# GAT layer: the sums turned and kept one tile later, and no memset behind a gather

## What was changed

In the GAT loop the call that writes a memset of 70 half-precision columns behind each gather goes, and with it the memset's own semaphore wait. TensorE's `turn_sums` and VectorE's `keep_sums` get a lag of 7 tiles in place of 6. ScalarE's exponential of the rescaling factors comes with slot 6 in place of 5, GpSimd's merging 18 tiles behind the gathers in place of 17, and the tail raises the factors of both last batches.

```diff
--- before.py
+++ after.py
@@ -308,7 +308,6 @@
     k.twice = k.w["twice"]
     k.att1 = k.sb("att1", [F, HEADS1])
     k.pause = k.fb[:, 0:PAUSE // 2].bitcast(FP16)
-    k.breath = k.wide[:, 0, 512:512 + PAUSE // 8].bitcast(FP16)
     one, two = k.soft1, k.soft2
     k.att_loads = [(columns[:, :], ins["columns"])]
     k.late_loads = [(early_matrices, ins["early_matrices"]),
@@ -2001,7 +2000,7 @@
 
 
 
-    MERGED, FRONT = 17, 64
+    MERGED, FRONT = 18, 64
 
     def __init__(self, k, st, ring):
         self.k, self.a, self.heads, self.ring = k, k.soft2, HEADS2, ring
@@ -2156,7 +2155,7 @@
             self.lower(dve, t.rounds, t.slot // BATCH)
 
     def beside_copy(self, act, t):
-        part = self.at_slot(t, 5)
+        part = self.at_slot(t, 6)
         if part:
             self.raise_factors(act, *part)
 
@@ -2167,7 +2166,8 @@
         return [(last - 1, 1), (last, 0)]
 
     def tail_raise(self, act):
-        self.raise_factors(act, *self.ends()[1])
+        for g, half in self.ends():
+            self.raise_factors(act, g, half)
 
     def tail_spreads(self, pe):
         for n, (g, half) in enumerate(self.ends()):
@@ -2296,7 +2296,6 @@
                         for j in range(SUB):
                             if n < k.tiles:
                                 gather_rows(k, pool, table, rows(t), rows_loaded, t, j)
-                                rest(k, pool, paused, t, j, k.breath)
                             fold.beside_gathers(pool, n, at, j)
                     pool.wait_ge(fold.rows_added, k.tiles)
                 else:
@@ -2385,7 +2384,7 @@
                     pe.transpose(turned_bank(t), k.tile_rows[t.two][:, :],
                                  k.ident[0:cells, 0:cells]).then_inc(sums_turned, 1)
                 if gat:
-                    over_tiles(pe, k.tiles, [(3, scores), (1, features), (6, turn_sums), (4, turn_top), (4, turn),
+                    over_tiles(pe, k.tiles, [(3, scores), (1, features), (7, turn_sums), (4, turn_top), (4, turn),
                                              (5, sums)], head=2, ring=ring)
                     fold.tail_spreads(pe)
                 else:
@@ -2496,7 +2495,7 @@
                                         "p (z c) -> p z c", z=heads)[:, :, 0:WIN]).then_inc(kept, 1)
                     fold.behind_keeping(dve, t)
                 if gat:
-                    over_tiles(dve, k.tiles, [(3, tops), (0, onehots), (6, keep_sums), (1, leaky),
+                    over_tiles(dve, k.tiles, [(3, tops), (0, onehots), (7, keep_sums), (1, leaky),
                                               (4, best_of_nodes), (4, edge_weights)], head=3, ring=ring)
                     fold.tail_takes(dve, kept)
                 else:
```

## The computation

```python
xl = (h @ Wl + bl).reshape(n, H, D)          # n = 3125, H = 2, D = 128
xr = (h @ Wr + br).reshape(n, H, D)
e = leaky_relu(xl[src] + xr[dst], 0.2)
alpha = einsum('ehd,hd->eh', e, att)
m = segment_max(alpha, dst); a = exp(alpha - m[dst]); z = segment_sum(a, dst)
msg = xl[src] * (a / (z[dst] + 1e-16))[..., None]
out = segment_sum(msg, dst, n).mean(axis=1)
return x + out + h @ res_W + bias
```

## The kernel as it stood

| | |
|---|---|
| time, median of 3 runs | 4629.5 us (4627.71 to 4633.75) |
| profiled execution, its own time | 4631.93 us |
| profiled execution, span | 4630.2 us |
| mean granted TensorE clock | 0.878 |
| TensorE busy | 4005.5 us (87%) |
| GpSimd busy | 3362.7 us (73%) |
| VectorE busy | 2892.2 us (62%) |
| ScalarE busy | 1776.8 us (38%) |
| first gather of the GAT loop | 1978.31 us |
| last memset behind one of its gathers | 3175.93 us |

### Its profile

How to read it: one execution, slowest core, us unless ns; L and a number is a source line. 1 busy time by engine, 2 the same in 40 slices (tenths; PEclk the granted TensorE clock), 3 DMA queues, 4 the chain that set the end, 5 groups by cost and what they waited for, 6 DMA issues and landing times. The chain is left out here.

```text
span 4630.2 us, 92081 instructions
## 1 busy us (share of the span) xinstructions
PE 4005.5 (87%) x22818; PEld 2247.5 (49%) x22818; DVE 2892.2 (62%) x8482; ACT 1776.8 (38%) x4516; POOL 3362.7 (73%) x5174
## 2 busy tenths in 40 slices
PE   3997948889998888589998898997799999999977
PEld 1333534455554554444444444444456666666652
DVE  7996043333333333666666666665688888888859
ACT  3774033444444444433333333332322222222217
POOL 0123248888888888388888888885488888888862
PEclk8998967776767777689899999988899999999999
DMA  2222612222222222243333333331466666666650
GB/s 84 81 81 84 206 58 59 59 59 59 59 57 58 59 59 56 72 116 105 102 104 105 102 104 104 103 103 42 81 104 104 104 104 105 104 104 104 104 104 14
DMA packets 377447, 402.62 MB, mean 87 GB/s; under 512 B 86457, under 2 KB 322502, under 8 KB 377030
## 3 DMA queue, kind: packets, MB, share of 16 engines
q0 software_dynamic: 151904, 198.72, 22.6%
q1 hardware_dynamic: 225382, 202.21, 15.7%
HBM read 312.91 MB, written 87.78 MB: 87 GB/s over the span
## 5 line engine op out<-in xcount | busy, mean ns | idle before, releaser
L1736 POOL DMA_INDIRECT sums<-gathered,idx x606 | 989.5, 1633 | 217.7 <-issue 164.8
L897 POOL DMA_INDIRECT gathered<-table,sources x952 | 915.6, 962 | 166.5 <-issue 159.7
L1598 PE MATMUL bank<-wide 128*128 128x512 bf16 x3636 | 851.8, 380 | 0.0
L2412 ACT ACTIVATE msg<-bank,neg_top 80x512 f32<-80x512 f32 (+1 forms) x404 | 275.6, 682 | 843.7 <-DVE neg_top L2466 841.2
L1598 PEld LDWEIGHTS bank<-wide 128*128 128x128 bf16 x3636 | 347.5, 98 | 364.3 <-issue 1.9
L2464 DVE TENSOR_REDUCE neg_raw<-bank 80x1 f32<-80x512 f32 (+1 forms) x404 | 276.7, 685 | 390.7 <-PE bank L2342 329.1
L897 POOL DMA_INDIRECT wide<-table,sources x464 | 446.8, 963 | 77.3 <-issue 76.4
L2321 PE MATMUL bank<-ident,gathered 128*128 128x128 f32 x1360 | 290.6, 326 | 163.0 <-DMA gathered<-table,sources 136.7
L2321 PEld LDWEIGHTS bank<-ident,gathered 128*128 128x128 f32 x1360 | 190.1, 163 | 452.1 <-DMA gathered<-table,sources 214.8
L1237 POOL TENSOR_TENSOR acc<-acc,msg 128x20 f32 x404 | 108.2, 268 | 409.2 <-issue 246.2
L2342 PE MATMUL bank<-zact,att_cells 128*80 128x512 f32 x404 | 323.2, 895 | 0.0
(11 more groups left out here) (414 smaller groups left out, 8166.3 us busy)
## 6 DMA issues: line engine op xcount, KB each, us to landing
zact<-in_src_flat SPq DMA_DIRECT2D x202, 192.0 KB, 3.2
edge_rows<-in_attr_rows SPq DMA_DIRECT2D x202, 128.0 KB
dst_pair<-local_rows SPq DMA_DIRECT2D x177, 128.0 KB, 3.3
gathered<-table,sources POOLq DMA_INDIRECT x952, 2.6
dst_pair<-local_rows SPq DMA_DIRECT2D x202, 64.0 KB
counts<-wide SPq DMA_DIRECT2D x4, 3000.0 KB
counts<-fm_ab SPq DMA_DIRECT2D x4, 3000.0 KB
fm_ab<-counts SPq DMA_DIRECT2D x4, 3000.0 KB, 11.1
```

The lines of the kernel that those rows point to most:

```text
L897: pool.indirect_dma_start(out=g[:, j, :], out_offset=None, in_=table, in_offset=bass.IndirectOffsetOnAxis(ap=mine, axis=0)).then_inc(rows_ ...
L1598: pe.matmul(k.bank[b][:, :], k.split[t.two][:, c, :], k.source_hot[t.two][:, b * CHUNK:(b + 1) * CHUNK], start=first, stop=c == PARTS - 1, ...
L1736: pool.indirect_dma_start(out=k.sums[j], out_offset=bass.IndirectOffsetOnAxis(ap=k.idx[t.slot][:, j:j + 1], axis=0), in_=out_rows(t)[:, j, ...
L2412: act.activation(raised(t), score_bank(t), ACT.Exp, bias=k.neg_top[lanes(t), bass.ds(t.t, 1)], accum_out=k.weight_sum[lanes(t), bass.ds(t. ...
```

## Expected

GpSimd's unbroken stream was taken to bound the GAT loop. About 90 us for the memsets, less a sixth for TensorE's low-clock stretches and 1 us for a longer tail, gave 4555 us, range 4525 to 4605 us.

## Measured

Change in run time: -1.8%.

The changed kernel takes 4546.7 us (median of 8 runs, 4537.9 to 4553.3) against 4629.65 us for the kernel before in 8 runs: a ratio of 0.9817 with a 95% interval of 0.9807 to 0.9828, 83 us less.

A forecast was written before the change was run, and what follows sets the result against it.

The forecast's parts named there:

- The term for the memsets: GAT loop, GpSimd's stream: four memsets per tile go, 0.45 us per tile over 202 tiles, about 90 us saved.
- The discount for TensorE: GAT loop: TensorE has only 0.17 us per tile to spare, gathers sometimes wait for row buffers; a sixth taken off.
- the first term: GAT loop: the saving from removing four memsets per tile from GpSimd's stream, about 90 us.
- the 1 us for a longer tail: Tail after the GAT loop: 1 us taken off the gain because the tail gets longer.
- The rival for a slower kernel: TensorE's clock in the GAT loop: 0.80 granted in place of 0.92, about 4670 us; slower was given 7%.
- The later turn of the sums: GAT loop: TensorE's transpose and VectorE's copy move by the same tile, ScalarE's copy gets unneeded room; counted zero.

## Review

### Why the prediction was right, and which terms were mis-sized

The prediction was 4555 us with a range of 4525 to 4605 us, and "faster" with a chance of 84%. The kernel came to 4546.7 us from 4629.65 us. The direction and the mechanism were right. The size, 83 us against 75 us forecast, fell well inside the range, but in part by luck: two terms of the sum were off in opposite directions.

**The main cause: every memset stood on GpSimd's unbroken stream.** The prediction said that GpSimd sets the pace of the GAT loop and that removing four memsets per tile shortens the loop by their share of that stream. With the memset alone taken out of the kernel before, the time was 4546.8 us against 4627.7 us for the kernel before, run beside it: 80.9 us, which is the whole gain of the change within its noise. With a second memset behind each gather it was 4701.6 us, 73.9 us more than with one. Taking 808 memsets out and putting 808 more in moves the time by about the same amount, 0.100 and 0.091 us each. The pace per tile fell from 5.97 to 5.58 us.

**The term for the memsets was a little too large.** The prediction took 0.11 to 0.12 us each from the time between a memset's start and the next operation's start, 90 us in all. What went is the difference of the intervals from gather to gather, on average 0.11 us over a 2x20 operation (1.47 to 1.36 us) and 0.10 us over a 128x40 operation (1.53 to 1.43 us): without the memset the next operation starts 0.01 to 0.03 us after the gather's end and not at it. In the first tiles, where a gather then follows directly on a gather, only 0.03 us went (1.29 to 1.25 us), since the idle time ahead of the next gather grew from 0.16 to 0.30 us when the memset left; at 0.11 us each these some 70 memsets alone make 5 us too much. The gain between the first and the last gather was 80 us, 10 us less than the term.

**The discount for TensorE was wrong.** The prediction read TensorE's 269.68 us busy of 300 us as 5.37 us of work per tile and its waits as 0.62 us per tile, gave it 0.17 us to spare after the change, and took off a sixth of the gain. When the changed kernel was run with three gathers per tile in place of four, which leaves a quarter of the rows out but keeps all of TensorE's work, it took 4378.1 us, and TensorE did a tile in 4.73 us, busy for 299.73 of 300 us at a granted clock of 1.00. Its reserve in the changed kernel is therefore 5.58 - 4.73 = 0.85 us per tile. So the stretches in which gathers were to wait for free row buffers did not come: in the loop of the changed kernel at most one gather waited for a row buffer, 0.3 us. The 15 us taken off for them were wrong, the first term was 10 us too large, and the 1 us for a longer tail had no counterpart. These errors nearly cancel and make 6 of the 8 us by which the forecast is high.

TensorE's busy time per tile was longer than its need in the kernel before (5.37 us) and in the changed kernel (5.24 us: 282.01 us for 431 of GpSimd's instructions, eight a tile). The clock is one part of that: those stretches were granted 0.92 and 0.93, so some of the "busy" time is work at the lower level of 1.2 GHz. It is not all of it. In one stretch of the kernel before the granted clock was 1.00, and TensorE was still busy for 86.07 us in 100 us, 5.11 us per tile:

```profile
2450.00:2550.00 100.00, 86.07 (x672) 45.56 (x670) 68.75 (x202) 36.72 (x89) 89.24 (x202) 1.00 0.36 103
```

There the 136 turns of gathered rows take 24.9 us, 0.183 us each, and with three gathers per tile in a stretch at the same clock 168 of them take 23.2 us, 0.138 us each. With eight turns per tile this is 0.36 of the 0.38 us between 5.11 and 4.73 us. These are the matmuls that wait for gathers. In the kernel before the eight of a tile come in pieces as rows arrive, here 0.66 + 0.44 + 0.44 = 1.54 us busy:

```profile
2461.34 0.66 PE L2321 MATMUL bank<-ident,gathered 128*128 128x128 f32 x4
2462.16 0.44 PE L2321 MATMUL bank<-ident,gathered 128*128 128x128 f32 x2 [0.16 <-DMA gathered<-table,sources]
2463.52 0.44 PE L2321 MATMUL bank<-ident,gathered 128*128 128x128 f32 x2 [0.92 <-DMA gathered<-table,sources]
```

With three gathers per tile the eight go through in one piece of 1.09 us:

```profile
2600.68 1.09 PE L2322 MATMUL bank<-ident,wide 128*128 128x128 f32 x8
```

So part of the wait for gathers is counted as busy time of matmuls; why a piece costs more than its share of one run is not shown. The weight loads of the same turns show more of it: from 2200 to 3000 us of the kernel before they wait 59.1 + 44.5 + 24.7 = 128.3 us for gathers, where the matmuls show 83.7 us.

The Trainium skill, page "Trainium Kernel Development and Optimization", section "Performance Expectations", says that matmul busy time is a bad measure of how close a kernel is to the roofline, and names the weight loads' busy share as a good one. The trace agrees on the first: TensorE's matmul rows go from 94% busy to 99.9% between the changed kernel and the run with three gathers, which looks like 6% of room, while the pace rose by 18% (5.58 against 4.73 us). The weight loads go from 51% (152.66 of 300 us) to 58% (172.69 of 300 us), which is nearer, a rise by 13%; but their share alone would not have told the room here, since it is 58% when TensorE sets the pace.

**The feared fall of the clock did not come.** The rival for a slower kernel was a granted clock of 0.80 once TensorE's idle time was gone. Over seven stretches of 100 us from 2150 to 2850 us the mean was 0.94 before and 0.93 after, single stretches lying from 0.90 to 1.00 and from 0.86 to 0.97 (the prediction had looked at one stretch, granted 0.92). Over the same seven stretches in the run with three gathers, where TensorE hardly idles at all, it was 1.00 each time. The Trainium skill, page "TensorE: Matmul & The Clock Gate", section "What's actually happening", says that the throttled state is the default and activity releases it; by that rule less waiting gives more clock and not less. The trace agrees with that at full load. It is not a simple order, though: in the kernel before, one stretch of 100 us (2450 to 2550) was granted 1.00 with TensorE 86% busy.

**The later turn of the sums counted for nothing, as said.** With the lags alone changed the kernel took 4624.35 us against 4627.7 us, ratio 0.9992 with an interval of 0.9983 to 1.0001, and from first to last gather 1199.1 us against 1196.7 us. The prediction said that ScalarE's copy lacked no room, and inside the loop that holds. In the tail it does not: with the old lags, in the kernel before too, TensorE's last three turns of the sums wait 0.45 us each for that copy, 1.35 us together. These waits go with the new lags, where the prediction had added 1 us for a longer tail. The prediction also had VectorE's wait for that turn stay as it is. In 2200 to 2900 us it was 122 us before, 108 us with the lags alone, 97 us with the memset alone taken out, and 85 us with both changes. It fell, but VectorE is not what sets the pace, so nothing comes of it.

**The tail's 8 us are not shown to be the change's.** The time from the last gather to the last addition was 32.9 us in the profiled execution before and 24.7 us after. It was 25.9 us both with the lags alone and with the memset alone taken out. In the tail only TensorE works at length, and it was granted 0.66 of its clock there in the execution before and 0.90 in the one after, 0.79 and 0.88 in the other two. One execution of each does not show more than that this varies. It may also be why the profiled executions differ by 89 us and the medians by only 83 us.

Open: what lifts the idle time ahead of a gather from 0.16 to 0.30 us when a gather stands directly before it was not tried.

### What to carry to other kernels

Where one engine's stream has no wait in it, every instruction there costs about its time from start to next start, however short and useless for others it is, and doubling such an instruction prices it nearly as well as removing it does (0.091 against 0.100 us here). Size it by the interval between two fixed points of the stream, with and without it, and not by its own duration, here 0.18 us shown and 0.10 us paid, and only 0.03 us where a gather then stood directly behind a gather. Don't read the reserve of the second engine from its busy time or its waits while it waits for the first, here 0.17 us read and 0.85 us found: let the first do less work, keep all of the second's, and see the pace that comes out.

### What the runs showed of the hardware beyond that

- A gather directly behind a gather starts 0.30 us after its end; behind a small operation or a memset on GpSimd it starts 0.16 us after that operation's end. GpSimd's timeline in the first tiles of the changed kernel, where nothing stands between the gathers:

```profile
1977.04 0.95 POOL L896 DMA_INDIRECT gathered<-table,sources  x1 [0.30 <-issue]
1978.29 0.95 POOL L896 DMA_INDIRECT gathered<-table,sources  x1 [0.30 <-issue]
```

  With the memset between them the kernel before had 1.28 us from gather to gather (2005.48 to 2006.76), and this one has 1.25 us (1977.04 to 1978.29):

```profile
2005.48 0.95 POOL L897 DMA_INDIRECT wide<-table,sources  x1 [0.16 <-issue]
2006.41 0.19 POOL L906 MEMSET wide<- 128x70 f16 x1
2006.76 0.95 POOL L897 DMA_INDIRECT wide<-table,sources  x1 [0.16 <-issue]
```

- TensorE was granted its full clock while it was 99.9% busy: 1.00 in each of seven stretches of 100 us from 2150 to 2850 us with three gathers per tile, against 0.86 to 0.97 in the same stretches of the changed kernel, where it was 93% to 97% busy with short waits for gathered rows.
